# A recurrent scan: the gate of the norm on ScalarE, the norm's sum ahead of the outer product on VectorE

### Which function is being tuned?

```python
def step(state, rkv):
    r_t, k_t, v_t = rkv
    pred = jnp.einsum('bhij,bhj->bhi', state, k_t)
    err = pred - v_t
    state = dec * state - et * (err[..., :, None] * k_t[..., None, :])
    n = jnp.maximum(jnp.sqrt(jnp.sum(state * state, axis=(-2, -1), keepdims=True)), 1e-08)
    state = state * jnp.where(n > max_norm, max_norm / n, 1.0)
    wkv = jnp.einsum('bhij,bhj->bhi', state, r_t)
    return (state, wkv)
...
state, wkv = jax.lax.scan(step, state0, (rs, ks_, vs))
```

### What was edited?

ScalarE now writes the gate grow9[8] from its own Relu's result, as x - relu(x - 1), which is the smaller of x and 1, between the Exp and the scaled copy. The factor decay squared moves into err9[8], which held 1.0 and is set once ahead of the loop. VectorE loses the instruction L1382. On VectorE the sum of the norm (L1375 before) now stands ahead of the outer product (L1372 before), and waits for the gate as well; the state update waits for the outer product. The counts of both semaphores follow.

```diff
             dve.wait_ge(s_unit, 13)
-            dve.memset(err9[:, 8:9], 1.0).then_inc(s_unit, 1)
+            dve.tensor_copy(err9[:, 8:9], decay2).then_inc(s_unit, 1)
...
             for g in range(T):
-                n = 8 * g + 8
-                m = 4 * g + 4
+                n = 7 * g + 8
+                m = 5 * g + 5
...
-                dve.wait_ge(scan_step, n - 1)
+                dve.wait_ge(scan_step, n)
                 dve.tensor_tensor(prod, before.rearrange("p (i j) -> p i j", j=HD8), kj, ALU.mult)\
                    .then_inc(scan_step, 1)
                 dve.wait_ge(scan_step, n + 1)
                 dve.tensor_reduce(pred, prod, AX_X, ALU.add).then_inc(scan_step, 1)
-                dve.wait_ge(scan_norm, m - 1)
+                dve.wait_ge(scan_norm, m - 2)
                 dve.wait_ge(scan_step, n + 2)
...
-                dve.tensor_tensor(outer, err.rearrange("p (i o) -> p i o", o=1).broadcast_to([P, HD8, HD8]),
-                                  ke, ALU.mult).then_inc(scan_step, 1)
+                dve.wait_ge(scan_norm, m - 1)
                 dve.wait_ge(scan_step, n + 4)
                 dve.scalar_tensor_tensor(a0_step[:, 160:169], err9, 1.0, grow9, ALU.mult, ALU.mult,
                                          accum_out=a0_small[:, 0:1]).then_inc(scan_step, 1)
+                dve.tensor_tensor(outer, err.rearrange("p (i o) -> p i o", o=1).broadcast_to([P, HD8, HD8]),
+                                  ke, ALU.mult).then_inc(scan_step, 1)
                 dve.wait_ge(scan_norm, m)
-                dve.wait_ge(scan_step, n + 5)
+                dve.wait_ge(scan_step, n + 6)
                 dve.scalar_tensor_tensor(after, before, a0_DF[:, col], a0_step[:, 64:128],
                                          ALU.mult, ALU.add).then_inc(scan_step, 1)
-                dve.wait_ge(scan_step, n + 6)
-                dve.tensor_scalar(grow9[:, 8:9], a0_small[:, 0:1], decay2, decay2, ALU.mult, ALU.min)\
-                   .then_inc(scan_step, 1)
...
             for g in range(T):
-                m = 4 * g + 4
-                act.wait_ge(scan_step, 8 * g + 14)
+                m = 5 * g + 5
+                act.wait_ge(scan_step, 7 * g + 13)
...
                 act.activation(a0_F[:, g + 1:g + 2], a0_small[:, 2:3], ACT.Exp, scale=-0.5).then_inc(scan_norm, 1)
+                act.activation(grow9[:, 8:9], a0_small[:, 1:2], ACT.Identity, bias=a0_small[:, 0:1], scale=-1.0)\
+                   .then_inc(scan_norm, 1)
                 act.wait_ge(scan_norm, m + 3)
```

More of the change, by code:

```diff
@@ L1376, in a0_vector @@
                                          accum_out=a0_small[:, 0:1]).then_inc(scan_step, 1)
+                dve.tensor_tensor(outer, err.rearrange("p (i o) -> p i o", o=1).broadcast_to([P, HD8, HD8]),
+                                  ke, ALU.mult).then_inc(scan_step, 1)
                 dve.wait_ge(scan_norm, m)
-                dve.wait_ge(scan_step, n + 5)
+                dve.wait_ge(scan_step, n + 6)
                 dve.scalar_tensor_tensor(after, before, a0_DF[:, col], a0_step[:, 64:128],
                                          ALU.mult, ALU.add).then_inc(scan_step, 1)
-                dve.wait_ge(scan_step, n + 6)
-                dve.tensor_scalar(grow9[:, 8:9], a0_small[:, 0:1], decay2, decay2, ALU.mult, ALU.min)\
-                   .then_inc(scan_step, 1)
-            dve.wait_ge(scan_step, 8 * T + 8)
-            dve.wait_ge(scan_norm, 4 * T + 4)
+            dve.wait_ge(scan_step, 7 * T + 8)
+            dve.wait_ge(scan_norm, 5 * T + 5)
             W3 = r3(a0_tmp)
@@ L2548, in _ @@
             act.sem_inc(b0_out, 4)
-            act.sem_inc(scan_norm, 4)
+            act.sem_inc(scan_norm, 5)
             for semaphore, of_batch in ((hd_proj, 2), (hd_projected, 3), (hd_scores, PAIRS8),
```

### What did one profiled run look like?

One profiled execution on the slowest core, in us unless ns is written; L12 is line 12 of the kernel. 1 busy time (PEld: TensorE's weight loads), 2 busy tenths in 40 slices (PEclk: granted clock), 3 DMA queues, 4 the chain that ended last, 5 costly groups with the idle time before them and its releaser, 6 DMA issues. The chain is left out here.

```text
span 5863.9 us, 168549 instructions
## 1 busy us (share of the span) xinstructions
PE 4682.8 (80%) x67664; PEld 2980.4 (51%) x67664; DVE 4221.8 (72%) x6571; ACT 4239.0 (72%) x8543; POOL 2640.2 (45%) x1155
## 2 busy tenths in 40 slices
PE   1000699999999999976667699999999999969888
PEld 0000466666666666632222366666666666635454
DVE  6889677777777777655656577777777777756666
ACT  4664577777777777648888677777777777748778
POOL 0000555565556566414353566565656566501330
PEclk6555899999999999976666799999999999979999
DMA  1000222222222222200000122222222222200000
GB/s 54 1 1 0 70 57 66 59 68 57 68 57 69 57 65 63 50 14 1 0 0 1 35 57 66 61 64 65 66 59 68 62 65 61 56 17 1 4 3 8
DMA packets 181390, 248.73 MB, mean 42 GB/s; under 512 B 52076, under 2 KB 80232, under 8 KB 180072
## 3 DMA queue, kind: packets, MB, share of 16 engines
q1 hardware_dynamic: 176264, 221.95, 15.2%
q10 hardware_dynamic: 4320, 15.73, 1.0%
HBM read 43.50 MB, written 5.24 MB: 8 GB/s over the span
## 5 line engine op out<-in xcount | busy, mean ns | idle before, releaser
L402 PE MATMUL PS<-arena 128*128 128x512 f32 x2304 | 1199.4, 617 | 28.2 <-ACT arena L766 18.1
L1089 POOL TENSOR_TENSOR lns<-arena 128x1024 f32<-128x1024 f32 x192 | 545.7, 2842 | 999.4 <-DVE arena L975 702.0
L1089 POOL TENSOR_TENSOR arena<-arena 128x1024 f32<-128x1024 f32 x192 | 548.1, 2855 | 466.1 <-DVE arena L975 466.1
L964 DVE TENSOR_REDUCE arena<-arena 128x32 f32<-128x2048 f32 x192 | 439.0, 2286 | 429.4 <-ACT arena L766 429.4
L461 PEld LDWEIGHTS PS<-arena 64*64 64x64 f32 x24576 | 491.4, 135 | 197.4 <-issue 196.0
L1092 POOL TENSOR_TENSOR arena<-arena 128x1024 f32<-128x1024 f32 x192 | 548.9, 2859 | 0.0
L1092 POOL TENSOR_TENSOR lnc<-arena 128x1024 f32<-128x1024 f32 x192 | 546.3, 2845 | 0.0
L461 PE MATMUL PS<-arena 64*64 64x32 f32 x24576 | 521.9, 223 | 9.8 <-issue 8.4
L2484 POOL TENSOR_TENSOR arena<-arena 128x1024 f32<-128x1024 f32 x128 | 297.0, 2355 | 464.0 <-ACT arena L2315 464.0
L402 PEld LDWEIGHTS PS<-arena 128*128 128x128 f32 x2304 | 377.3, 192 | 251.1 <-issue 112.3
L765 ACT ACTIVATE arena<-PS 128x512 f32<-128x512 f32 x768 | 472.9, 616 | 31.5 <-PE PS L402 20.0
(11 more groups left out here) (277 smaller groups left out, 10739.3 us busy)
## 6 DMA issues: line engine op xcount, KB each, us to landing
arena<-arena SPq DMA_DIRECT2D x2880, 64.0 KB, 2.0
arena<-in_L_ffn_Wqkv ACTq DMA_DIRECT2D x30, 512.0 KB, 4.1
arena<-in_L_ffn_Wo SPq DMA_DIRECT2D x48, 128.0 KB
scratch<-arena SPq DMA_DIRECT2D x4, 1024.0 KB, 4.6
arena<-scratch SPq DMA_DIRECT2D x4, 1024.0 KB, 7.9
arena<-in_L_ffn_W SPq DMA_DIRECT2D x12, 341.0 KB, 2.9
arena<-in_L_ffn_Wqkv SPq DMA_DIRECT2D x6, 512.0 KB, 4.5
arena<-in_ffn_scales SPq DMA_DIRECT2D x12, 128.0 KB, 3.0
```

What stands on the lines that cost most here:

```text
L402: pe.matmul(PS[:, QKV + bank, :], xs[uu % 2][:, par * P:(par + 1) * P], w, start=True, stop=True).then_inc(qkv_ready, 1)
L964: dve.tensor_reduce(nrm[:, 3, :], h3(sq), AX_X, ALU.add).then_inc(norm2_own, 1)
L1089: pool.tensor_tensor(halves(heads(t2)), halves(heads(raws[par]))[:, :, ::-1, :], sine, ALU.mult)\
```

### How fast was the old version?

| what | value |
|---|---|
| profiled execution | 5865.68 us |
| its span | 5863.9 us |
| ScalarE Relu L1455, 256 instructions | 75.4 us busy, 169.0 us idle before them, released by L1375 |
| ScalarE Ln L1457, 256 instructions | 75.4 us busy |
| ScalarE Exp L1459, 256 instructions | 51.9 us busy |
| ScalarE scaled copy L1461, 256 instructions | 75.4 us busy |
| one turn of ScalarE | Relu starts at 302.21, Ln at 302.54, Exp at 302.86 (0.20 us long, ends at 303.06), scaled copy at 303.10 |
| idle time of ScalarE before the Relu of one turn | 0.59 us |

### What happened to the run time?

New time over old: 1.0098, so slower.

The changed kernel takes 5938.79 us (median of four runs, 5934.71 to 5945.98), the kernel before in the same comparison 5876.62 us (5873.59 to 5888.46): the ratio is 1.0098, with a 95% interval of 1.0076 to 1.0119. That is 62 us more. The forecast was slower, at 5908 us (5890 to 5922): the side is right, the size is about half of what came, and the time lies outside the range.

A forecast was written before the change was run, and what follows sets the result against it. The prediction took the scan's 256 turns of tiny tiles passed between VectorE and ScalarE as the bound; 0.33 + 0.29 + 0.26 + 0.27 + 0.27 + 0.48 = 1.90 us a turn, 33 us more in all, gave 5908 us (5890 to 5922).

The forecast's parts named there:

- the scan is all on the path: Whole scan: 256 turns of 1.77 us on VectorE, about 454 us of the span, all on the path.
- the removed gate brings the product nearer to the update: VectorE, start of a turn: without the gate the product starts 0.33 us after the update, not 0.39, minus 0.06.
- the gate fits into ScalarE's waiting: ScalarE, after the Exp and before the scaled copy: the gate fits into the 0.59 us ScalarE waits each turn.
- the loop over ScalarE: Rival: sum, Relu, Ln, Exp, error, growth, sum limits both kernels; turn about 1.72 us, 5862 us; no separate chance given.
- The sum from one turn's terms: One turn on VectorE: six start-to-start terms give 1.90 us, 0.13 more than before; times 256, 33 us.
- reduce to error: VectorE, reduce start to error start: 0.26 us, the gap before the error probably falling from 0.10 to 0.04, minus 0.06.
- growth to sum: VectorE, growth start to sum start: the sum waits for the growth itself, 0.27 us instead of 0.32, minus 0.05.
- Update to product: VectorE, state update start to product start: 0.29 + 0.04 = 0.33 us, not 0.39, minus 0.06.
- product to reduce: VectorE, product start to reduce start: 0.29 us of the turn.
- error to growth: VectorE, error start to growth start: 0.27 us of the turn.
- Sum to update: VectorE, sum start to update start: the update waits out the outer product, 0.48 us instead of 0.18, plus 0.30.

### Why was the prediction right on the side and wrong on the size?

The main cause of the loss is the order of two instructions on VectorE: the outer product stands behind the sum of the norm instead of ahead of it. Ahead of the sum it ran while the growth was being finished, which the sum had to wait for anyway. Behind it nothing is left to fill that wait, and the update has to wait out the outer product. With this order given to the kernel before, and nothing else changed, the scan took 510.5 us instead of 455.8, and the program 5941.69 us against 5881.21 (ratio 1.0087). Of the 61.8 us that the changed kernel's scan lost, the order alone accounts for 54.7 us. How dear the order is depends on how the waits are written, as shown below.

Point by point:

- That the scan is all on the path, and so every change of a turn counts 256 times: right. The scan grew by 61.8 us and the program by 62 us.
- That the removed gate brings the product nearer to the update (0.33 us instead of 0.39): right, 0.32 us. With the gate moved to ScalarE and the outer product left ahead of the sum, the scan took 443.4 us, 12.4 us less than before. In the changed kernel the move gains nothing: against the order alone (510.5 us) its scan of 517.6 us is 7.1 us longer, as the move also puts a second wait ahead of the sum, where nothing hides it. With that wait taken away again the scan is 494.6 us, and there the move is worth 15.9 us.
- That the gate fits into ScalarE's waiting: right. It ends 0.76 us before the sum starts (301.26 and 302.02), and ScalarE's idle time in a turn rose from 0.59 to 0.79 us.
- That the loop over ScalarE might be what limits both kernels, for 5862 us: this did not happen. With the order alone changed, ScalarE did what it did before, and the turn went from 1.77 to 2.00 us. In the changed kernel the Exp ends 0.34 us before the error that needs it starts (301.07 and 301.41).
- The sum from one turn's terms: wrong, and this is the step that failed, in two of its terms, from reduce to error and from growth to sum. It gave 1.90 us; the trace has 2.02. Update to product, product to reduce and error to growth were forecast at 0.33, 0.29 and 0.27 us and came at 0.32, 0.30 and 0.26. Reduce to error was put at 0.26 us and took 0.33, because its gap of 0.10 us before was read as a wait for the Exp, which would vanish. The kernel before already spoke against that: its Exp ended at 303.06, ahead of the reduce (303.09). Growth to sum was put at 0.27 us and took 0.35, because its second wait was put at nothing. Sum to update was put at 0.48 us and took 0.46, by two errors that cancel: the outer product starts 0.09 us after the sum and not 0.18, but the update starts 0.11 us after its end and not 0.04.

What stood in place of the failed step: three instructions (error, sum, update) have two waits in the code, and the forecast let all three start 0.04 us after the result that they need. The wait given second is an instruction of its own, 0.02 us long on VectorE's queue, and the compute instruction behind it starts 0.05 us later: 0.11 us from result to start. The second wait was always the one for VectorE's own last result, which comes last. With the two waits in the other order, in all three places, the gaps fell to 0.04 us, the scan from 517.6 to 460.6 us and the program to 5885.62 us, against 5881.21 of the kernel before (ratio 1.0, 0.9983 to 1.0016). With only the second wait ahead of the sum taken away, by waiting for the gate at the error, the program took 5922.02 us and the scan 494.6 us.

The kernel before had such waits too, so their cost is not all new. Its error started 0.10 us after the reduce, and its update 0.09 us after the outer product's end (303.87 and 303.96), 0.04 us behind a separate wait instruction, where the changed kernel has 0.11 us. The idle time ahead of the update rose from 5.3 to 27.6 us mainly because the kernel before was reading the sum's accumulator in that stretch (303.87 to 303.95), which counts as busy. So what the change added is the second wait at the sum, 0.08 us a turn. The waits of the error and of the update cost much the same in both kernels, and the forecast let them fall to 0.04 us.

Two ways back were thus found from the changed kernel's 517.6 us: putting the outer product back ahead of the sum took 74.2 us off the scan, and turning the waits with the outer product left behind the sum took 57.0 us off. No run turned the waits of the kernel before. It stays open how much it would gain, and so what the order alone costs where every wait is in the cheaper order; the accumulator read, which ended at 303.95, may have held its update as well.

The Trainium skill says in Perfetto Trace Analysis, section Identifying Dependency Chains, that an instruction that waits for several engines may have EventSemaphore instructions put in front of it. This case's trace agrees: there are 256 of them at each of the three places, 21 ns long each. The Trainium skill's page VectorE: DVE Perf Modes, section Rules for kernel authors, advises for chained VectorE instructions to "Minimize op *count*, not sems". The runs here differ from that for instructions this small: with the outer product behind the sum in both kernels, the one with one VectorE instruction less a turn and one wait more has the longer scan (517.6 against 510.5 us), and turning the order of waits without changing any instruction took 57.0 us off. The Trainium skill's page VectorE: DVE Perf Modes, section The DRAIN you can't avoid, says that a next instruction that is not held starts earlier, and the trace agrees: the outer product starts 0.09 us after a sum of 0.17 us.

### What carries over to other kernels?

In a chain of tiny dependent instructions, cost a turn by starts and not by durations, and ask of each independent instruction which wait it fills: moved one place, it can cost about its whole way through the engine (here 0.28 us a turn between the sum and the update, of which 0.05 us came back ahead of the sum) while the total work stays the same or shrinks. Where an instruction needs two waits, give first the one that will be satisfied last, so that the separate wait instruction is over before the result comes; here that was worth 0.07 us for each such place and turn. Before an idle gap is put down to another engine, compare the time at which that engine was done, and compare the gap with that of an instruction with a single wait.

### What did the runs show of the hardware that was not expected?

- Of two waits written ahead of a VectorE instruction, the second one ran as a separate instruction of 21 ns. Behind it the start came 0.11 us after the awaited result, against 0.04 us with the wait on the instruction itself. Ordered so that it is satisfied early, it cost nothing that shows: the gap was 9.2 to 9.5 us over 256 turns, like that of an instruction with a single wait.
- The outer product can start while the sum's accumulator is being read: both stand at 302.11, 0.09 us after a sum of 0.17 us. With the outer product ahead of the sum, the update came next and started 0.17 us after the sum (301.40 and 301.57); it had two waits, one of them for the outer product, which ended at 301.47, so which of the two things held it is not shown.
- The same four ScalarE instructions plus the gate (0.28 us long) take little more time on that engine, 1.23 us from the Relu's start to the scaled copy's end against 1.19 us: the gate starts 0.11 us after the Exp and the scaled copy 0.18 us after the gate, both within the durations of those ahead of them, since neither waits for the one directly ahead.
